# First attention: TensorE's pieces for the next batch moved ahead of the wait for each unit's difference

## What was changed

In the loop over the units of a batch, the next batch's values and projections (`ahead`), the first value product (`weigh(b, 0)`) and the turned results of the batch before (`result_T`) stand ahead of the waits for the unit's difference and for the free bank, and so ahead of the unit's four transposes. Nothing is added or removed, and the other engines' queues keep their order.

```diff
                     if more and u == UN - 1:
                         pe.wait_ge(s.exp_done, 2 * (UN * b + u))
                         project(b + 1, 1, 0, 0)
+                    if more:
+                        ahead(b + 1, u)
+                    if u == QT + 1:
+                        weigh(b, 0, more)
+                    if last_too and u in (4, 6):
+                        result_T(b - 1, u // 2 - 2, more)
                     pe.wait_ge(s.diff_ready, UN * b + u + 1)
                     if u >= 2:
                         pe.wait_ge(s.diffT_copied, UN * b + u - 1)
                     for kt in range(QT):
                         last = nc.tensor.transpose(...)
                     last.then_inc(s.diffT_ready, 1)
-                    if more:
-                        ahead(b + 1, u)
-                    if u == QT + 1:
-                        weigh(b, 0, more)
-                    if last_too and u in (4, 6):
-                        result_T(b - 1, u // 2 - 2, more)
                     if more and u == UN - 1:
                         project(b + 1, 1, 1, 1)
```

## The computation

```python
q = rope(x @ wq.T); k = rope(x @ wk.T)       # 4 half heads of 64
v = (x @ wv.T).reshape(b, t, 2, 128)
probs = softmax(einsum('bhtd,bhsd->bhts', q, k) / SCALING)
probs = probs.reshape(b, 2, 2, t, t)
diff = probs[:, :, 0] - lam * probs[:, :, 1]
attn = einsum('bhts,bhsd->bhtd', diff, v)
attn = attn * rsqrt(mean(attn * attn, -1) + EPS) * subln_weight
x = layernorm(x + attn.reshape(b, t, 256) @ wout.T)
```

## Where the time went without the edit

| | |
|---|---|
| median of 3 runs | 2917.26 us (2910.13 to 2923.85) |
| the profiled execution | 2913.7 us, span 2912.0 us |
| mean granted clock of PE | 0.911 |
| busy over the span | PE 86%, VectorE (DVE) 56%, ScalarE (ACT) 42%, GpSimd (POOL) 22% |

### Profiler output for the unedited kernel

One profiled execution on the slowest core, in us unless ns is written; L12 is line 12 of the kernel. 1 busy time (PEld: TensorE's weight loads), 2 busy tenths in 40 slices (PEclk: granted clock), 3 DMA queues, 4 the chain that ended last, 5 costly groups with the idle time before them and its releaser, 6 DMA issues. The chain is left out here.

```text
span 2912.0 us, 42971 instructions
## 1 busy us (share of the span) xinstructions
PE 2517.4 (86%) x11856; PEld 1869.0 (64%) x11856; DVE 1640.8 (56%) x3758; ACT 1215.5 (42%) x2416; POOL 640.7 (22%) x792
## 2 busy tenths in 40 slices
PE   7888862999999985877887766999999999999997
PEld 5566542877777763443443334888788878887886
DVE  5878753667676765666666643444544454445444
ACT  4444421555555541544444432334343333433442
POOL 1122210000000001323333321333233323333332
PEclk9998976999999995778778877999999999999998
DMA  2000004555555535434433413333343333333332
GB/s 111 15 7 14 0 10 57 147 132 129 131 127 126 129 88 137 116 99 111 112 96 96 119 34 92 111 110 112 91 128 113 114 107 112 111 108 109 113 110 77
DMA packets 117343, 281.16 MB, mean 97 GB/s; under 512 B 23336, under 2 KB 24360, under 8 KB 116600
## 3 DMA queue, kind: packets, MB, share of 16 engines
q1 hardware_dynamic: 117240, 280.01, 35.3%
HBM read 237.19 MB, written 34.11 MB: 93 GB/s over the span
## 5 line engine op out<-in xcount | busy, mean ns | idle before, releaser
L1268 POOL TENSOR_TENSOR moe1e_scaled<-moe1e_silu,moe1e_share 128x512 f32<-128x512 f32 x256 | 332.2, 1298 | 717.6 <-ACT moe1e_silu L1129 717.6
L1176 DVE TENSOR_TENSOR moe1e_act<-ps,moe1e_scaled 128x512 f32<-128x512 f32 x264 | 182.4, 691 | 494.1 <-POOL moe1e_scaled L1268 494.1
L1031 PE MATMUL ps<-xT_high,moe1e_guh 128*128 128x512 f32 (+1 forms) x1056 | 413.2, 391 | 17.2 <-DVE moe1e_gul L1163 15.9
L1031 PE MATMUL ps<-xT_low,moe1e_guh 128*128 128x512 f32 (+1 forms) x1056 | 411.6, 390 | 0.0
L1031 PE MATMUL ps<-xT_high,moe1e_gul 128*128 128x512 f32 (+1 forms) x1056 | 411.4, 390 | 0.0
L1145 ACT CAST moe1e_acth<-moe1e_act 128x512 fp32r<-128x512 f32 x264 | 164.2, 622 | 480.4 <-DVE moe1e_act L1176 480.4
L1901 DVE CUSTOM_DVE_ANT_0 ps<-ps,c_causal 128x384 f32<-128x384 f32 (+3 forms) x512 | 241.9, 512 | 179.9 <-PE ps L1527 169.1
L1780 ACT ACTIVATE c_probs<-ps 128x512 f32<-128x512 f32 (+1 forms) x384 | 189.9, 525 | 234.3 <-PE ps L1540 232.8
L1031 PEld LDWEIGHTS ps<-xT_high,moe1e_guh 128*128 128x128 f32 x1056 | 198.7, 188 | 62.5 <-issue 18.8
L1129 ACT ACTIVATE moe1e_silu<-ps 128x512 f32<-128x512 f32 x264 | 157.9, 598 | 190.7 <-PE ps L1031 190.7
L1186 DVE TENSOR_TENSOR moe1e_actl<-moe1e_act,moe1e_acth 128x512 fp32r<-128x512 f32 x264 | 181.6, 688 | 95.2 <-ACT moe1e_acth L1145 94.9
(11 more groups left out here) (257 smaller groups left out, 5044.7 us busy)
## 6 DMA issues: line engine op xcount, KB each, us to landing
moe1e_share<-share SPq DMA_DIRECT2D x256, 256.0 KB, 3.7
moe1e_raw<-in_units SPq DMA_DIRECT2D x128, 384.0 KB, 3.0
moe0e_share<-share SPq DMA_DIRECT2D x92, 512.0 KB
moe0e_raw<-in_units SPq DMA_DIRECT2D x92, 256.0 KB, 3.7
parts<-c_high SPq DMA_DIRECT2D x64, 256.0 KB, 3.2
c_q_stack<-parts SPq DMA_DIRECT2D x64, 192.0 KB, 3.4
c_k_stack<-parts SPq DMA_DIRECT2D x64, 192.0 KB, 4.4
parts<-c_low SPq DMA_DIRECT2D x32, 256.0 KB, 3.3
```

Source lines behind the costliest of these rows:

```text
L1031: last = nc.tensor.matmul(ps[:, 2 * h + part, :], a, x[:, c, ds(blk * BLOCK + h * T, T)], start=c == 0 and n == 0, stop=c == DC - 1 and n ...
L1176: nc.vector.tensor_tensor(act_all[:, k, h, :], ps[:, 2 * h + 1, :], scaled[:, h, :], ALU.mult)\
L1268: nc.gpsimd.tensor_tensor(scaled[:, h, :], silu[:, h, :], shares[:, T * h:T * h + T], ALU.mult)\
```

## Timing with the edit

The edit hardly moved the run time (-0.29%).

| | before | changed |
|---|---|---|
| median of 20 runs each | 2913.25 us (2907.98 to 2924.41) | 2908.14 us (2891.43 to 2916.97) |
| ratio | | 0.9971, 95% interval 0.9958 to 0.9983 |
| the profiled execution | 2913.7 us, span 2912.0 us | 2916.97 us, span 2915.2 us |
| busy PE, DVE, ACT, POOL | 86%, 56%, 42%, 22% | 87%, 56%, 42%, 22% |

The kernel became 0.29% faster, about 8.4 us (0.0029 x 2913.25). The ratio is that of the means of the 20 runs, 2915.23 and 2906.76 us; the medians lie 5.1 us apart (0.18%), which is inside the interval too. The changed kernel's profiled execution is the longest of its 20 runs, so its whole span can't be compared; the stage can. First, the waits of PE from 60 to 470 us in the changed kernel: what waited, for whom, us in total, times, longest. The transposes now stand at line 303.

What follows compares the result with a forecast made beforehand. No engine is full in the first attention; PE mostly idles before the difference's transposes. Costs of 0.66 + 0.59 less 0.5 us gave some 0.7 us a batch, +5.6 us over eight batches: 2922 us, range 2909 to 2935.

Steps and rivals of the forecast that it cites:

- the sign of the effect: Whole kernel: slightly slower, +5.6 us over eight batches; slower by over 0.5% had chance 0.14, faster by over 0.5% 0.1.
- What bounds the stage: First attention: no engine full, PE busy 40.58 of 45.60 us a batch, most idle time before the difference's transposes, 25.8 us.
- The cost, transposes plus copy before the squares: Behind the first value product: unit 5's transposes 0.66 us and copy 0.59 us now come before ScalarE's squares, delaying unit 7's exponentials.
- The gain at the value product's start: First value product of a batch: may start some 0.5 us earlier, as transposes no longer stand ahead of it.
- is lost again at the wait for exponentials: Units before the value product: PE's filled idle time brings nothing, since the late transposes' copies also delay ScalarE.
- this wait and the transposes: Ahead of the first value product: transposes no longer take 1.0 us there.
- later scores: Before the value product: about half of the 1.0 us goes to scores waiting for later exponentials, an estimate.
- Its own way to a faster time: First attention: filled gaps are kept, or hold PE's clock up, 1.5 us a batch, 2905 us; faster by over 0.5% 0.1.
- Was it the clock?: First attention: filled gaps might hold PE's clock up, an alternative within the faster case of 1.5 us a batch, 2905 us.
- The sum: First attention: 0.66 + 0.59 - 0.5, some 0.7 us more a batch; eight batches +5.6 us, rest of kernel untouched.

## Afterwards

### Why the prediction was wrong

The prediction said slightly slower, 2922 us with 2909 to 2935 as the range, and gave 0.76 to a time within 0.5%. The time is within 0.5%, but on the other side: 0.9971 of before, 2908.14 us, just under the range, and the sign of the effect was wrong. That it stayed within 0.5% is luck as far as the working goes: 5.6 us more were forecast and 8.4 us less came, both inside the 14.6 us. The forecast was also built on 2917.26 us, the median of three runs of before; 20 runs have 2913.25 us, which alone makes 4.0 of the 13.9 us between 2922 and 2908.14.

**The main cause of the outcome.** A batch of the first attention takes 47.56 us instead of 48.70 us. PE reaches the first value product 2.16 us earlier, and 1.02 us of that goes back to the four transposes and their copy, which now stand between the value product and unit 7's exponentials. This was shown by undoing one part at a time. With the value product alone put back the batch takes 48.43 us; with the next batch's pieces alone put back it takes 48.57 us; with the turned results alone put back 47.98 us. Either of the first two takes most of the 1.14 us away: they are no sum of parts, but two conditions of one gain.

**What bounds the stage: right.** No engine is full, and most of PE's idle time stood in its wait for the difference, ahead of the transposes. That wait fell from 25.8 to 18.2 us between 60 and 470 us.

**The cost, transposes plus copy before the squares: right, and nearly its size.** The prediction had 0.66 + 0.59 = 1.25 us; measured is 1.02 us, in the time from the first to the second value product (8.82 to 9.84 us; back to 8.81 us with the value product put back). A kernel that also lets ScalarE take the squares first brings that stretch to 8.92 us and is 0.40% faster than before (0.22% to 0.58%). In the first attention's last batch, which has no next batch to work for, the period even rises, from 47.04 to 47.74 us, but PE's mean clock also fell there, from 0.89 to 0.79; the kernel with the turned results alone put back takes 47.20 us there at 0.89.

**The gain at the value product's start: the step that failed.** The prediction gave it 0.5 us; it is 2.16 us. It reasoned that the idle time filled in units 0 to 4 "is lost again at the wait for exponentials, since their copies also delay ScalarE". The opposite happened. Before the change ScalarE's own order held its exponentials back: the copy of the next batch's values stands before unit 4's exponentials, and waited 0.83 us for PE, which had put those values behind the transposes. With the values in front the copy finds them ready, and unit 4's exponentials start 0.88 us earlier; with the next batch's pieces alone put back they start as late as before. The turned results in front take another 0.42 us off the way to unit 7's scores. All this brings unit 7's scores, which stand right ahead of the value product, 1.02 us earlier. And the value product no longer waits for unit 5's difference and its transposes, which gives the other 1.14 us; where the value product alone is put back, that wait grows to 1.35 us. The prediction had put this wait and the transposes at 1.0 us together, nearly right, and took 0.5 us off for later scores, where 1.02 us had to be added. Its own way to a faster time, the filled gaps kept at 1.5 us a batch, is in its first half what happened, at 1.14 us. Perfetto Trace Analysis in the Trainium skill (Identifying Performance Opportunities, Optimization Strategy) advises to find what blocks the gaps of the engine at hand and to let those dependencies start sooner. Here the gap that the prediction left out was one of ScalarE, 15.6 us in 12 waits of the values' copy, and not one of PE's.

**Was it the clock?** No. In most batches PE's clock falls to half for a stretch shortly after the first scores, in the batch read in full for 6 us before and 3 us after. But at equal stretches of 3.4 us the period is 48.70 us before and 47.56 us after. Before the change the batches with 6.8 us take the same 48.70 us, and after it a batch at full clock throughout takes the same 47.57 us. VectorE starts unit 3's maxima 12.05 us after the first scores in both kernels. Where a stretch falls on work that the batch waits for, it does cost. The kernel with only the pieces of units 0 and 1 in front took 50.19 us a batch at best, 1.49 us more than before, since its idle time gathered to 2 us in one piece, PE's clock fell, and the following pieces ran at half rate; in its other batches the output product ran at half clock as well, and they took 51.3 to 51.5 us. So the clock can undo such a move; in the full change the values fill this gap.

**The sum.** The prediction had 0.7 us a batch more, 5.6 us in all. From the start to the next stage's first matrix product the traces give 430.3 us before and 422.7 us after, 7.6 us less: 6.5 us by the seventh batch's square sums, 0.7 us lost in the last batch, 1.8 us won at the stage's end, where PE's clock was 1.00 instead of 0.59 for the output product. The last is no direct part of the change: the same stretch takes 21.7 or 23.5 to 23.9 us in the eight kernels, whatever their order. The runs say 8.4 us (0.17% to 0.42% of the time), which agrees. That the profiled execution of the changed kernel is longer than that of before comes mostly from the second attention: from its first to its last score product it took 578.6 us instead of 569.3, with the same instructions, at a granted clock of 0.77 instead of 0.79. Over the kernels tried, this unchanged stretch varies from 568 to 583 us, more than the whole effect.

### What to carry to other kernels

Where several engines walk through fixed orders, moving a piece on one of them is priced on the others too: look for the copy that another engine has placed before its critical work, and ask whether the move lets it find its data ready. Gains that need each other look worthless one at a time: here the move without the next batch's pieces gave 0.13 us, without the value product 0.27 us, and whole 1.14 us of a batch. When the effect is a third of a per cent, the period of a repeated stage in the trace shows it to some 0.02 us, if batches are compared in which the clock's falls touch nothing that the batch waits for, while single whole times scatter by more than the effect. And one batch is not enough to price a clock effect: look through all of them for those with and without it.

### What the runs showed of the hardware

PE's granted clock often falls to half during or after a pause of about 2 us within a busy loop, but not each time, and what it costs depends on where it falls. Windows of the batch compared, before and after:

```profile
223.05:227.15 4.10, 1.67 (x15) 1.07 (x14) 4.04 (x6) 1.45 (x4) 0.00 (x0) 0.95 0.00 0
227.15:233.30 6.15, 5.85 (x26) 4.71 (x28) 5.59 (x16) 2.53 (x7) 1.22 (x2) 0.50 0.24 85
```

```profile
218.97:223.07 4.10, 1.66 (x15) 1.07 (x14) 4.04 (x6) 1.45 (x4) 0.00 (x0) 1.00 0.00 0
...
223.96:227.20 3.24, 3.24 (x17) 3.24 (x16) 2.90 (x9) 1.32 (x4) 0.00 (x0) 0.50 0.49 162
```

These stretches, after a pause of 2.4 us on PE, cost nothing, as VectorE is what the batch waits for there. That is seen from the batch before the change whose stretch is shorter and whose period is 48.70 us all the same, and from the batch of the changed kernel that has the same pause of 2.44 us but no fall, and takes 47.57 us (its whole period is shown):

```profile
325.73:329.14 3.41, 2.91 (x14) 2.09 (x13) 3.03 (x10) 2.01 (x5) 0.00 (x0) 0.50 0.00 0
```

```profile
305.67:353.24 47.57, 39.86 (x210) 27.50 (x209) 37.73 (x71) 22.11 (x51) 10.41 (x9) 1.00 0.00 0
```

In the batch of the changed kernel that takes 49.45 us instead of 47.57, a stretch lies under the output product and the first scores:

```profile
262.00:264.00 2.00, 0.70 (x4) 0.27 (x2) 1.99 (x2) 0.93 (x2) 2.00 (x2) 1.00 0.00 0
264.00:266.00 2.00, 1.44 (x4) 1.23 (x5) 1.94 (x4) 0.64 (x1) 0.49 (x1) 0.71 0.00 0
266.00:268.00 2.00, 2.00 (x5) 1.09 (x4) 0.98 (x3) 0.00 (x0) 0.00 (x0) 0.50 0.00 0
```

The second half of that output product takes 3.52 us instead of 2.04, after a pause of 1.86 us; in the batch compared above the same pause is followed by no fall:

```profile
217.00 2.04 PE L334 MATMUL ps<-a_wo,a_attnT 128*128 128x256 f32 x8 [1.86 <-DVE a_z L576]
```

```profile
264.56 3.52 PE L334 MATMUL ps<-a_wo,a_attnT 128*128 128x256 f32 x8 [1.86 <-DVE a_z L576]
```

The whole batch takes 1.9 us more: 1.48 us come from the output product, and 0.41 us more have come up by unit 7's scores. A second stretch of 6.8 us follows the first scores there, which is the likely reason, but was not tried by itself. TensorE: Matmul & The Clock Gate in the Trainium skill (Part 1, The HAM clock gate) has this gate at one of two levels, which give the array 1.2 or 2.4 GHz, and at none between. This case's rows agree: stretches read 0.50 or 1.00, and values between them are windows that hold some of both.
